# Another order of the TensorE work inside one period of an attention stage: score pairs side by side, maximum tiles in groups of three and two

## What was changed

Both score pairs of a key tile now stand next to each other. Between them and the V products stand two, three, two and one maximum tiles (with the single one and the next two on the two sides of a V product). The "dif" tile becomes the second of its eight and the "sum" tile the last. The number of instructions of each kind, their shapes, the ring of three banks and the four score banks stay as they are. The order of unit 0's own maximum tiles, ahead of the first period, isn't changed.

```diff
             else:
                 order = []
-                shape = ("dif", 1, 0, 1, "sum", 0, 1, 0)
+                shape = (1, "dif", 0, 1, 0, 1, 0, "sum")
...
-                shape = ["values", "tile", "tile", "scores"] + turn + ["tile", "scores"] + ["tile"] * late
-                shape += ["out", "tile", "tile", "values", "tile", "scores", "tile"] + ["tile"] * late
-                shape += ["scores", "tile", "out"]
+                shape = ["values", "tile", "tile", "scores"] + turn + ["scores", "tile"] + ["tile"] * late
+                shape += ["tile", "tile", "out", "values", "tile", "tile"] + ["tile"] * late
+                shape += ["scores", "scores", "out", "tile"]
```

## The computation

```python
def _L1_attn_ref(x, Wq, bq, Wk, bk, Wv, bv, Wo, bo):
    q = jnp.einsum('bsd,ed->bse', x, Wq) + bq
    k = jnp.einsum('bsd,ed->bse', x, Wk) + bk
    v = jnp.einsum('bsd,ed->bse', x, Wv) + bv
    ...
    scores = jnp.einsum('bhqd,bhkd->bhqk', q, k) / math.sqrt(D_K)
    attn = jax.nn.softmax(scores, axis=-1)
    out = jnp.einsum('bhqk,bhkd->bhqd', attn, v)
    out = out.transpose(0, 2, 1, 3).reshape(b, s, D_MODEL)
    return jnp.einsum('bsd,ed->bse', out, Wo) + bo
```

## Baseline

| | |
|---|---|
| time, median of 3 runs | 1084.24 us (1081.65 to 1085.27) |
| the profiled execution | 1087.64 us, span 1085.9 us |
| PE busy | 933.7 us (86%) |
| DVE busy | 782.2 us (72%) |
| ACT busy | 728.7 us (67%) |
| exponentials, L1317 | x512, 1023 ns each, 83.2 us idle before them, nearly all for PE L1151 |
| maximum reads, L1216 | x768, 684 ns each, 78.5 us idle before them, nearly all for PE L1066 |
| V products, L1163 | x2048 |

### Its profile

How to read it: one execution, slowest core, us unless ns; L and a number is a source line. 1 busy time by engine, 2 the same in 40 slices (tenths; PEclk the granted TensorE clock), 3 DMA queues, 4 the chain that set the end, 5 groups by cost and what they waited for, 6 DMA issues and landing times.

```text
span 1085.9 us, 17723 instructions
## 1 busy us (share of the span) xinstructions
PE 933.7 (86%) x5737; PEld 458.4 (42%) x5738; DVE 782.2 (72%) x1815; ACT 728.7 (67%) x1052; POOL 269.0 (25%) x435
## 2 busy tenths in 40 slices
PE   8797933957696999999999999999999999983592
PEld 4366422953342333333333333333333333343592
DVE  5765651654585999999999999999999997232363
ACT  4553621745014898898989889989989898852371
POOL 3700644442692000007200009000000000003442
PEclk9997975988557999999999999999999999995796
DMA  8700091226590000007000008000000000000223
GB/s 239 114 1 1 0 123 50 69 70 174 136 131 6 2 1 2 2 1 77 16 2 1 2 2 89 3 2 1 2 2 1 2 2 2 1 18 22 57 66 92
DMA packets 58172, 43.01 MB, mean 40 GB/s; under 512 B 17776, under 2 KB 50416, under 8 KB 57584
## 3 DMA queue, kind: packets, MB, share of 16 engines
q0 software_dynamic: 28512, 19.87, 13.3%
q1 hardware_dynamic: 29584, 22.17, 8.1%
HBM read 22.14 MB, written 14.72 MB: 34 GB/s over the span
## 4 chain that ended last, share of the span: by engine, by line
PE 75%; POOL 7%; DVE 6%; ACT 4%; DMA 4%; issue 3%; SPq 0%; DVEq 0%; POOLq 0%; ACTq 0%
PE psum L1163 21%; PE psum L1066 14%; PE psum L1151 10%; PE psum L1070 6%; PE psum L359 5%; PE psum L700 4%; PE psum L711 4%; POOL qk_rows L1403 3%; POOL sorted_in L871 3%; ACT probs L1317 3%; PE psum L284 2%; PE psum L311 2%; DMA q_rows<-osb 1%; PE psum L297 1%; DVE stats L237 1%
## 5 line engine op out<-in xcount | busy, mean ns | idle before, releaser
L1317 ACT ACTIVATE probs<-psum 128x1024 f32<-128x1024 f32 x512 | 496.0, 1023 | 83.2 <-PE psum L1151 82.7
L1216 DVE TENSOR_REDUCE maxima<-psum 128x1 f32<-128x512 f32 x768 | 483.6, 684 | 78.5 <-PE psum L1066 78.0
L1066 PE MATMUL psum<-qk_rows 64*128 64x512 f32 x768 | 329.7, 472 | 17.8 <-DMA qk_rows<-k_rows 13.5
L1163 PE MATMUL psum<-probs,VCUR 128*9 128x512 f32 x2048 | 268.4, 596 | 0.0
L1151 PE MATMUL psum<-qk_rows 64*128 64x512 f32 x1024 | 238.5, 424 | 10.3 <-DMA qk_rows<-shift_parts 8.6
L1066 PEld LDWEIGHTS psum<-qk_rows 64*128 64x128 f32 x768 | 138.4, 192 | 188.4 <-DVE maxima L1216 114.2
L1417 POOL DMA_DIRECT2D qk_rows<-shift_parts x32 | 17.9, 575 | 507.9 <-DVE shift_parts L1239 507.9
L1070 PE MATMUL psum<-mid_rows,qk_rows 64*128 64x512 f32 x256 | 131.2, 518 | 0.1
L1151 PEld LDWEIGHTS psum<-qk_rows 64*128 64x128 f32 x1024 | 111.8, 186 | 45.9 <-ACT probs L1317 20.0
L1308 ACT ACTIVATE XN<-psum 128x512 f32<-128x512 f32 x128 | 76.5, 598 | 51.3 <-PE psum L1070 51.3
L284 PE MATMUL psum<-ones 128*128 128x512 bf16 x69 | 28.8, 595 | 86.3 <-DMA sorted_in<-arena,dest 49.7
(11 more groups left out here) (179 smaller groups left out, 796.0 us busy)
## 6 DMA issues: line engine op xcount, KB each, us to landing
qk_rows<-q_rows POOLq DMA_DIRECT2D x128, 32.0 KB, 2.6
qk_rows<-k_rows POOLq DMA_DIRECT2D x16, 256.0 KB, 8.1
sorted_in<-osb SPq DMA_DIRECT2D x2, 1548.0 KB, 15.9
arena<-sorted_in SPq DMA_DIRECT2D x48, 64.5 KB, 1.8
W<-w SPq DMA_DIRECT2D x1, 2048.0 KB, 8.8
XT<-y_rows SPq DMA_DIRECT2D x8, 256.0 KB, 3.7
k_rows<-osb SPq DMA_DIRECT2D x4, 512.0 KB, 5.7
qk_rows<-zero_rows POOLq DMA_DIRECT2D x16, 128.0 KB, 2.9
```

The lines of the kernel that those rows point to most:

```text
L1066: nc.tensor.matmul(max_bank(u, at), queries, KS[rows_of(j, KFULL), at_k:at_k + BANK], start=True, stop=True).then_inc(s["max_raw"], 1)
L1163: mm = nc.tensor.matmul(bank(7)[32 * j:32 * j + VC, :], vcur[:, kt, n // NC * GH + j, :], probs[:, slot * BANK:(slot + 1) * BANK], start=( ...
L1216: nc.vector.tensor_reduce(maxima[:, to:to + 1], max_bank(u, at), AX.X, ALU.max).then_inc(s["max_read"], 1)
L1317: nc.scalar.activation(probs[:, slot * BANK:(slot + PAIR) * BANK], bank(first % SCORE_BANKS, PAIR), ACT.Exp, scale=SCALE).then_inc(s["exp_ ...
```

## Forecast, written ahead of the run

No engine full; a closed loop through the three-bank ring sets the 4.83 us period. Plain tile in front saves 3 to 4 us, sum last costs 1 to 2: about 2 us less, 1082.5 us, range 1069 to 1096.

## Measured

Change in run time: +0.89%.

| | before | after |
|---|---|---|
| time, median | 1084.76 us (1081.65 to 1085.36) | 1095.01 us (1092.08 to 1097.92) |
| ratio | | 1.0089, 95% interval 1.0062 to 1.0116 |
| the profiled execution | 1087.64 us, span 1085.9 us | 1095.66 us, span 1093.9 us |
| one unit of the attention | 39.1 us | 39.5 us |
| from the first copy of outputs to the last, 15 such intervals | 583.2 us | 588.4 us |

The account below looks back on a forecast made before the run.

Parts of the forecast that it names:

- the loop that it named: Steady attention period of 4.83 us: first plain tile, its read, the tile reusing its bank, V product, seven matmuls, V product.
- a closed loop through the three-bank ring: In the attention's steady period no engine is full; tile, read and bank reuse were said to set its 4.83 us.
- The loop has the same pieces: In the new order the period keeps tile, read, reuse, V product, seven matmuls, V product; only gain found 0.03 us.
- The plain tile in front: First maximum tile behind a V product: start to read 0.53 instead of 0.56 us, about 120 periods, 3 to 4 us gained.
- The sum as the last tile delays the turn: The longer-read sum stands last ahead of the join of the maxima, delaying each unit's turn; 1 to 2 us lost in all.
- Side-by-side score pairs may wait for the second exponential: Strongest way to slower: pairs wait and hold up the tiles behind; 0.1 us a period gives 1096 us; slower overall 0.29.
- this rival: The case of side-by-side score pairs waiting for the second exponential, 1096 us; no chance of its own, slower overall 0.29.

## Review

### Why the prediction was wrong: the loop that it named was not the longest one in the new order

**The main cause.** A period of the attention holds two V products, four score pairs and eight maximum tiles, which TensorE computes into a ring of three banks and VectorE reads. In both orders the second score pair of a period's first half waits for the exponential that frees its banks: its weights load 0.05 us behind the end of that exponential and about 0.55 us behind the first pair's. The old order has the third maximum tile ahead of this pair, 0.27 us behind the first pair; the new order has it behind the waiting pair, 0.66 us behind the first. VectorE therefore finishes reading the third and fourth tile late, and the seventh tile, which reuses the fourth tile's bank, delays the score pairs behind it, and so the next exponentials. This loop through three engines is 4.87 us long, where the old period was 4.80 to 4.83 us. It costs 0.38 us in a unit of eight periods (4.98 us over 13 of them) and 5.3 us from the first to the last copy of the outputs. Two cuts of the loop at different places removed the loss. With the first half's pairs apart the kernel took 1082.79 us, with the second half's apart 1082.67 us, beside 1086.68 us of the kernel before. A third run left TensorE's order as changed and halved the columns of one read in each period, 0.69 us to 0.42 us: 1080.63 us. The same shorter read in the kernel before left the unit at 39.1 us. And the new order with the old kinds of tiles took 1095.05 us, beside 1085.57 us: the whole loss.

**The change removes no instruction, and a closed loop through the three-bank ring sets the period.** Right for the order before, as far as the runs go: a VectorE read off this loop became 0.26 us shorter and the period stayed, and the plain tile put in front, which is on it, made the period 0.02 us shorter.

**The loop has the same pieces, so only 0.03 us a period changes.** This step failed. It was true of the loop that was examined: first plain tile, its read, the tile that reuses its bank, V product, seven matmuls, V product. In the old order with only the new kinds this loop is found again, 4.78 us long. But a new order of the same instructions also changes which of the other loops is the longest, and those weren't closed. The kernel before already had score pairs and exponentials waiting for each other: its exponentials started 0.53 us late in each period, waiting for score pairs, and its second score pair loaded its weights 0.05 us behind the end of an exponential (610.90 and 610.95). A wait of 0.53 us on an engine isn't spare time when the same exponentials release the next score pair. What was put behind that pair became late: a loop of 4.87 us.

**The plain tile in front gains 0.03 us in a period, 3 to 4 us in all.** Right in mechanism and somewhat too large. With only the kinds changed, start to read of that tile is 0.53 us (627.78 to 628.31) where it was 0.56 us, the kernel took 1082.90 us beside 1085.57 us, and the unit went from 39.1 to 38.9 us, 0.02 us in a period. In the changed kernel this gain can't be seen, as its loop is no longer the longest.

**The sum as the last tile delays the turn, 1 to 2 us in all.** Too large. (The sum is the one tile in eight with a longer read, which takes in the dif tile's; the turn, once in a unit, transposes the maxima.) From the dif tile ahead of a turn to the next, the old order took 5.40 us, the new kinds in the old order 5.41 us, and the changed kernel 5.36 us. Against a steady period of the same kernel (4.81 and 4.79 us) the new kinds alone lose 0.03 us in each of 15 turns, about 0.5 us.

**Side-by-side score pairs may wait for the second exponential and hold up the tiles behind; at 0.1 us a period, 1096 us.** This was given as the strongest way to a slower kernel, and it is what happened, at 0.06 to 0.07 us a period (0.08 us beside the 4.79 us of the new kinds in the old order); the measured time was 1095.01 us. The range of the forecast held this time only because it reached as far as this rival; the forecast itself pointed the other way. What was missing in the rival is the second half of the path. The wait alone is harmless: with the second half's pairs pulled apart the pair stood idle as long as in the changed kernel (30.8 us against 31.1 us over 480 us of the span), and the kernel was faster than before. It needs the reads of the third and fourth tile and the seventh tile's bank to come back to the score pairs. A list with each tile's predecessor in its bank (first to fourth, second to fifth, third to sixth, fourth to seventh) and the time at which it is free would have pointed there: in the changed kernel the fourth's read ends at 622.97, and the seventh is due with the sixth, at 622.95.

Two links of this chain show in single rows. First, TensorE doesn't pass by a pair that waits: in the changed kernel the third tile's bank had been read by 620.51 us (that read starts at 619.82), and yet its weights loaded only at 621.03 us, 0.11 us behind those of the waiting pair. The Trainium skill, "PSUM — Partial Sum Buffer", section "Engine vs sequencer instructions", states that TensorE's matmuls start and complete in program order while weight loads may overlap matmuls in flight; on the order, the trace agrees. Second, the late seventh tile makes the next exponentials late: they started 0.85 to 0.87 us behind the sixth tile where the seventh was late (618.06 to 618.93, 622.95 to 623.80), and 0.78 us (613.28 to 614.06) where it wasn't, though the score pair between them doesn't wait for VectorE's read. Whether the program order alone does this, or the half of the array's rows that the seventh tile and a matmul of that pair share, no run separates.

**What stays open.** The difference of the timed medians is 10.3 us (6.7 to 12.6 us by its interval). The traces show 5.3 us of it between the first and the last copy of the outputs. In the profiled executions the rest of the kernel took 502.7 us before and 505.5 us after. Of these 2.8 us, 2.6 us had passed by the first exponential (334.77 and 337.41 us), ahead of every period whose order was changed; the stretch from there to the first copy, the first unit, which does have the new order, took 48.6 and 48.8 us. In the six experiments the rest took 500.8 to 503.3 us, with no relation to the order, so that most of this part looks like scatter of single executions. Whether the attention of the timed executions lost more than that of the profiled ones wasn't settled. The sign and the removal of the loss don't hang on it: both kernels with the whole new order and full reads have units of 39.5 us and ratios of 1.009, the four without the closed loop but with the new kinds have units of 38.9 us and ratios below 1.

### What to carry to other kernels

When engines hand buffers round in rings and each is busy for nine tenths of a period or more, reordering the same instructions is not neutral: write down for each instruction which one frees its buffer, and close every loop, above all those through an engine that looks only slightly late. A wait in the trace is a cost only if the path that it delays returns to what it waits for; to find out, cut the path at a second place, or shorten one instruction on it, and leave the wait as it is. And look at what stands behind an instruction that waits, not only at how long it waits: here the pair waited for the same exponential in both orders, and the loss came from a tile that used to stand ahead of it and now stood behind.

### What the runs showed of the hardware

VectorE's reductions of 128x512 from PSUM last 0.68 us each in the trace but follow each other every 0.60 us; the next user of a bank starts only after the full 0.68 us (in the changed kernel the first tile is read from 620.80 to 621.49, and the weights of the tile that reuses its bank load at 621.54). For a reduction of half the columns 0.42 us was measured, so half the data takes more than half the time. And the part of this kernel ahead of the first and behind the last copy of the outputs, with the same instructions but for the order in the first unit, took between 500.8 and 505.5 us in eight profiled executions: nearly as much scatter as the effect studied here, which is why the unit times, not the whole times, told the theories apart.
